# Causal self-attention inside a decoder layer: two fp32r parts in paired 64-row halves, masks taken off the matmuls, query chunks outermost and last chunk first

## The diff under test

The q and k projections are split in two fp32r parts instead of three bf16 parts. Three products of parts are stacked on 48 rows, and two heads share the partitions: one in rows 0 to 63, the other in rows 64 to 127. The negated maxima are two rows more (50). The mask matmuls are gone: for the maxima the diagonal tile is reduced by one VectorE instruction that adds the mask tile, and after the exponential GpSimd zeroes the masked part of the diagonal blocks before the value matmul. Values are kept for all heads with their column of ones, so the copy of each group's values is gone. All groups are loaded at the start of the phase, the loop is unrolled, the order is all groups of the last chunk, then all of the one before it, and so on, and one planned order made with cost figures replaces the old plan.

```diff
-Q_PART = [0, 1, 2, 0, 1, 0]
-K_PART = [0, 0, 0, 1, 1, 2]
-KROWS = HD * len(Q_PART)
-MROWS = KROWS + 3
+HR = 2
+HALF = P // HR
+KROWS = 3 * HD
+MROWS = KROWS + 2
...
-        parts = ph.sb("parts", [P, SLOTS, 3, CH], BF16)
-        rem = ph.sb("rem", [P, SLOTS, CH])
+        parts = ph.sb("parts", [P, SLOTS, 2, CH], F32R)
...
+            def remainder(n):
+
+                dve.wait_ge(hi_ready, n + 1)
+                dve.tensor_tensor(parts[:, n % SLOTS, 1, :], banks[:, QB + n % 3, :], parts[:, n % SLOTS, 0, :], ALU.subtract)\
+                    .then_inc(lo_ready, 1)
...
+def chunk_order():
+
+    return [(g, qc) for qc in reversed(range(NC)) for g in range(NG)]
...
+            sp.dma_start(future[:, :], io["future"]).then_inc(future_in, 16)
+            load(0, 0, NC, stack_in[0])
+            sp.wait_ge(ones_set, 1)
+            for r in range(HR):
+                sp.dma_start(kst[r * HALF + KROWS:r * HALF + MROWS, :].bitcast(F32).rearrange("a (n t) -> a n t", t=CH),
+                             ones[:, :].bitcast(F32)).then_inc(ones_in, 16)
             sp.dma_start(wout[:, :, :], io["woutT"].rearrange("(k p) f -> p k f", p=P)).then_inc(wout_in, 16)
+            for g in range(1, NG):
+                load(g, 0, NC, stack_in[g])
+            for ci, (g, qc) in enumerate(chunks):
+                sp.wait_ge(ring_read, ring["rows", ci] + 1)
+                own = query(g, 0, qc * CH)
+                for r in range(HR):
+                    sp.dma_start(qst[r * HALF + KROWS:r * HALF + MROWS, own:own + 2 * CH].bitcast(F32)
+                                 .rearrange("a (n t) -> a n t", t=P),
+                                 nrow[r * NU:(r + 1) * NU, ci % 2, :].bitcast(F32)).then_inc(nm_in[ci % 2], 16)
...
-                if diagonal:
-                    last = pe.matmul(out[:, width - P:width], identb[:, :], mask_qk[:, :], start=False, stop=True)
-                return last
...
+                rows = rows_of(h, KROWS)
+                return pe.matmul(banks[:, bank, 0:width], qst[rows, at(query(g, h, qb * P), P)],
+                                 kst[rows, at(query(g, h, c * CH), width)], start=True, stop=True)
...
-                    if diagonal:
-                        last = pe.matmul(out[:, 0:P], identb[:, :], mask_kq[:, :], start=False, stop=True)
+                    rows = rows_of(h, MROWS)
+                    last = pe.matmul(banks[:, S + h, off:CH], kst[rows, at(query(g, h, kb * P), P)],
+                                     qst[rows, at(query(g, h, qc * CH + off), CH - off)], start=True, stop=True)
...
+                if diagonal_step(k):
+                    pe.wait_ge(masked, masks_to[k + 1])
...
+                for pair in range(2):
+                    pool.wait_ge(exp_done, 2 * k + pair + 1)
+                    own = prob[:, k % 3, 2 * pair:2 * pair + 2, off:off + P]
+                    pool.affine_select(out=own, in_=own, pattern=[[0, 2], [1, P]], compare_op=ALU.is_ge, fill=0.0,
+                                       base=0, channel_multiplier=-1).then_inc(masked, 1)
...
+                if u not in junk_of:
+                    return dve.tensor_reduce(out, banks[:, bank, 0:width], AX.X, ALU.max)
+                n = junk_of[u]
+                if n >= 2:
+                    dve.wait_ge(ring_read, ring["max", diagonal_tiles[n - 2]] + 1)
+                return dve.tensor_tensor_reduce(junk[:, n % 2, 0:width], banks[:, bank, 0:width], future[:, CH - width:CH], 1.0,
+                                                NEGBIG, ALU.add, ALU.max, out)
```

More of the change, by code:

```diff
@@ L339, in causal_steps @@
     return [(qc, kb, max(kb - BPC * qc, 0) * P) for qc in range(NC) for kb in range(BPC * (qc + 1))]
[L342 to L394, removed]
@@ new lines, in chunk_order, with __init__, weave, ring_cost @@
+def chunk_order():
+    return [(g, qc) for qc in reversed(range(NC)) for g in range(NG)]
+class Plan:
+    RING = 3
+    SLOTS = 3
+    AFTER = 4
+    def __init__(self):
+        self.chunks = chunk_order()
+        self.tiles, self.steps, self.last_tile, self.first_step, self.last_step = [], [], {}, {}, {}
+        for ci, (g, qc) in enumerate(self.chunks):
+            for qb in range(qc * BPC, (qc + 1) * BPC):
+                for c in range(qc + 1):
+                    for h in range(HG):
+                        self.tiles.append((ci, qb, c, min(CH, (qb + 1) * P - c * CH), h))
+            self.last_tile[len(self.tiles) - 1] = ci
+            self.first_step[ci] = len(self.steps)
+            self.steps += [(ci, kb, off) for q, kb, off in causal_steps() if q == qc]
+            self.last_step[ci] = len(self.steps) - 1
+        self.order = []
+        self.weave()
+        self.ring = {item: n for n, item in enumerate(i for i in self.order if i[0] in ("max", "rows", "out"))}
+    def weave(self):
+        pe = dve = act = 0.0
+        bank_free, pair_free, slot_free = [0.0] * self.RING, [0.0] * 2, [0.0] * self.SLOTS
+        rows_ready, exp_end, value_end, copied = {}, {}, {}, {}
+        maxima = [("max", u) for u in range(len(self.tiles))]
+        score, value, ring_n = 0, 0, 0
+        due, outs, ocopies, splits = [], [], [], []
+        def ring_cost(item):
+            return 100 + 1.04 * self.tiles[item[1]][3] if item[0] == "max" else 250 if item[0] == "rows" else 800
+        while maxima or due or outs or ocopies or value < len(self.steps):
+            head = None
+            if due and (due[0][0] <= 0 or not maxima):
+                head = due[0][1]
+            elif outs and (copied[outs[0][1]] <= pe or not maxima):
+                head = outs[0]
+            elif maxima:
+                head = maxima[0]
+            choices = []
+            if score < 2 * len(self.steps):
+                k, pair = score // 2, score % 2
+                ci = self.steps[k][0]
+                if ci in rows_ready and k <= value + self.SLOTS - 1 and not (ocopies and k > self.last_step[ocopies[0]] + 2):
+                    choices.append((max(pe, pair_free[pair], rows_ready[ci]), 0, "score"))
+            if head:
+                ready = max(pe, bank_free[ring_n % self.RING])
+                if head[0] == "out":
+                    ready = max(ready, copied[head[1]])
+                choices.append((ready, 1, "ring"))
+            if value < len(self.steps) and (value, 1) in exp_end:
+                ci, kb, off = self.steps[value]
+                before = copied.get(ci - 1, 0.0) if kb == 0 else 0.0
+                if not (kb == 0 and ci >= 1 and ci - 1 not in copied):
+                    choices.append((max(pe, exp_end[value, 1], before), 2, "value"))
+            if not choices:
+                ci = ocopies.pop(0)
+                self.order.append(("ocopy", ci))
+                act = max(act, value_end[self.last_step[ci]]) + 600
+                copied[ci] = act + 100
+                outs.append(("out", ci))
+                continue
+            start, _, kind = min(choices)
+            pe = start
+            if kind == "score":
+                k, pair = score // 2, score % 2
+                ci, kb, off = self.steps[k]
+                self.order.append(("score", k, pair))
+                pe += 80 + (CH - off) * 0.6
+                done = value_end.get(k - self.SLOTS, 0.0)
+                act = max(act, pe + 60, done) + 200 + 1.667 * (CH - off)
+                pair_free[pair] = act + 60
+                masked = 900 if kb >= BPC * self.chunks[ci][1] else 100
+                exp_end[k, pair] = act + masked
+                score += 1
+                if ocopies and (value_end[self.last_step[ocopies[0]]] <= act or (pair and k == self.last_step[ocopies[0]] + 2)):
+                    ci = ocopies.pop(0)
+                    self.order.append(("ocopy", ci))
+                    act = max(act, value_end[self.last_step[ci]]) + 600
+                    copied[ci] = act + 100
+                    outs.append(("out", ci))
+            elif kind == "value":
+                ci, kb, off = self.steps[value]
+                self.order.append(("value", value))
+                pe += 30 + (CH - off) * 2.05
+                value_end[value] = pe + 100
+                if value == self.last_step[ci]:
+                    ocopies.append(ci)
+                value += 1
+            else:
+                if head[0] == "rows":
+                    due.pop(0)
+                    while splits:
+                        self.order.append(splits.pop(0))
+                elif head[0] == "out":
+                    outs.pop(0)
+                else:
+                    maxima.pop(0)
+                self.order.append(head)
+                pe += 250 if head[0] == "max" else 450
+                dve = max(dve, pe + 60) + ring_cost(head)
+                bank_free[ring_n % self.RING] = dve + 60
+                ring_n += 1
+                if head[0] == "rows":
+                    rows_ready[head[1]] = dve + 2700
+                if head[0] == "max":
+                    if splits:
```

(130 more changed lines are left out.)

330 lines of the change are left out of this document (85 added, 245 removed).

## What the kernel has to compute

```python
# T = 2048 tokens of 256 features, 16 heads of 16; float32 throughout
x = x + attn(layernorm(x))        # the part that the change touches
x = x + cross_attention(layernorm(x), ctx_1024)
x = x + expert_ffn(layernorm(x))

def attn(x):
    q, k, v = split(x @ w_qkv.T)                       # 16 heads of 16
    att = einsum('bhqd,bhkd->bhqk', q, k) * 16 ** -0.5
    att = where(causal, att, -inf)
    out = einsum('bhqk,bhkd->bhqd', softmax(att), v)
    return out @ w_out.T + b_out
```

## Where the time went without the edit

| what | value |
|---|---|
| kernel time, median of 3 | 1327.33 us |
| span of the profiled execution | 1328.6 us |
| TensorE matmul busy | 1139.3 us (86%) |
| VectorE busy | 913.7 us (69%) |
| ScalarE busy | 709.4 us (53%) |
| attention phase in the trace | about 61 to 582 us |

### One profiled run, no edit

How to read it: one execution, slowest core, us unless ns; L and a number is a source line. 1 busy time by engine, 2 the same in 40 slices (tenths; PEclk the granted TensorE clock), 3 DMA queues, 4 the chain that set the end, 5 groups by cost and what they waited for, 6 DMA issues and landing times. The chain is left out here.

```text
span 1328.6 us, 22410 instructions
## 1 busy us (share of the span) xinstructions
PE 1139.3 (86%) x7177; PEld 626.2 (47%) x7177; DVE 913.7 (69%) x1744; ACT 709.4 (53%) x861; POOL 229.6 (17%) x145
## 2 busy tenths in 40 slices
PE   5758999999799999984799998977398998989896
PEld 4623333333233333243699997966243333333334
DVE  7679988888578888229565554659747666666664
ACT  3503556665456566853333332223397888878781
POOL 0170000000000000025400000213523332323331
PEclk9959999999899999996899999886589999999998
DMA  4655104200700000031100000026200000000001
GB/s 125 180 81 82 16 2 63 34 1 2 98 2 2 2 1 1 1 117 52 42 0 0 0 0 9 1 64 130 48 1 1 0 0 0 0 0 0 0 0 64
DMA packets 29703, 40.69 MB, mean 31 GB/s; under 512 B 6145, under 2 KB 22657, under 8 KB 29537
## 3 DMA queue, kind: packets, MB, share of 16 engines
q1 hardware_dynamic: 28944, 39.41, 14.2%
q0 software_dynamic: 688, 0.33, 0.2%
HBM read 25.17 MB, written 8.39 MB: 25 GB/s over the span
## 5 line engine op out<-in xcount | busy, mean ns | idle before, releaser
L652 DVE TENSOR_REDUCE att_pmax<-att_banks 128x1 f32<-128x512 f32 (+3 forms) x640 | 352.1, 604 | 70.7 <-PE att_banks L530 41.9
L632 ACT ACTIVATE att_prob<-att_banks 128x1024 f32<-128x1024 f32 (+3 forms) x320 | 276.0, 895 | 227.0 <-PE att_banks L573 123.2
L530 PE MATMUL att_banks<-att_kst,att_qst 96*128 (+4 forms) x640 | 214.0, 363 | 47.3 <-DMA att_kst<-scratch_qk_parts 19.4
L569 PE MATMUL att_banks<-att_qst,att_kst 99*128 (+4 forms) x640 | 178.8, 352 | 1.5 <-ACT att_prob L632 0.6
L1552 PE MATMUL ffn_banks<-keep_stack,keep_w 96*128 (+1 forms) x512 | 164.3, 444 | 2.5 <-PEq L105 2.4
L1660 DVE SCALAR_TENSOR_TENSOR keep_v<-ffn_banks,keep_b,ffn_wide 128x512 f32<-128x512 f32 x128 | 95.9, 750 | 92.6 <-PE ffn_banks L1571 91.3
L530 PEld LDWEIGHTS att_banks<-att_kst,att_qst 96*128 96x128 bf16 (+1 forms) x640 | 60.8, 98 | 206.5 <-issue 103.3
L1538 POOL TENSOR_TENSOR keep_v<-keep_v 128x1024 f32<-128x1024 f32 x48 | 114.4, 2383 | 233.8 <-DVE keep_v L1660 233.8
L584 PE MATMUL att_banks<-att_prob,att_vg 128*32 128x512 f32 (+3 forms) x1280 | 149.2, 543 | 4.9 <-ACT att_osb L641 4.9
L1628 ACT ACTIVATE keep_attn<-ffn_banks,keep_b 128x1024 f32<-128x1024 f32 x128 | 135.4, 1110 | 32.5 <-PE ffn_banks L1552 30.6
L1628 ACT ACTIVATE ffn_hid<-ffn_banks,keep_b 128x1024 f32<-128x1024 f32 x128 | 135.6, 1110 | 30.8 <-PE ffn_banks L1552 27.6
(11 more groups left out here) (241 smaller groups left out, 1923.8 us busy)
## 6 DMA issues: line engine op xcount, KB each, us to landing
scratch_qk_parts<-qkv_parts SPq DMA_DIRECT2D x32, 192.0 KB, 3.1
att_kst<-scratch_qk_parts SPq DMA_DIRECT2D x18, 256.0 KB, 14.9
keep_stack<-route_th SPq DMA_DIRECT2D x32, 128.0 KB, 2.4
att_qst<-scratch_qk_parts SPq DMA_DIRECT2D x3, 768.0 KB, 9.5
qkv_x<-in_x SPq DMA_DIRECT2D x4, 512.0 KB, 7.9
keep_x<-in_x SPq DMA_DIRECT2D x4, 512.0 KB, 8.3
keep_stack<-route_tl SPq DMA_DIRECT2D x16, 128.0 KB, 2.4
out<-keep_x SPq DMA_DIRECT2D x4, 512.0 KB, 2.9
```

What stands on the lines that cost most here:

```text
L530: last = pe.matmul(out, qst[0:KROWS, at(query(r, h, qb * P), P)], kst[0:KROWS, at(query(r, h, c * CH), width)], start=True, stop=not diagonal)
L569: last = pe.matmul(out, kst[0:MROWS, at(query(g, h, kb * P), P)], qst[0:MROWS, at(query(g, h, qc * CH + off), CH - off)], start=True, stop ...
L632: act.activation(prob[:, s % 3, heads, off:CH], banks[:, 2 * pair:2 * pair + 2, off:CH], ACT.Exp, scale=SCALE).then_inc(exp_done, 1)
L652: return dve.tensor_reduce(pmax[:, n, c:c + 1], banks[:, bank, 0:width], AX.X, ALU.max)
```

## Forecast, written ahead of the run

VectorE was taken to bound the attention phase: 425 us plus 20 at the start and 12 at the tail, some 457 against 521, gain 64, less 12 given back; 1275 us expected, range 1240 to 1315.

## On the chip

Change in run time: +10.6%.

The changed kernel took 1467.53 us (median of 4 runs, 1463.78 to 1476.43) against 1327.4 us before. The ratio is 1.1056, with a 95% interval of 1.1013 to 1.1098: 140 us slower, where 52 us faster had been forecast.

A forecast was written before the change was run, and what follows sets the result against it.

The forecast's parts named there:

- the tail after the last row maximum: End of the attention phase: about 12 us after the last maximum, short because the smallest chunks come last.
- 425 had been forecast: VectorE's stretch of the attention phase: about 390 us of work at an estimated 91% busy, so 425 us.
- the first tile starts about 20 us after the phase begins: Start of the attention phase: the first tile waits for a whole group's load, about 20 us at 139 GB/s.
- two later losses together: Attention phase: first maxima rows queued behind 9 MB of loads, plus GpSimd's masking near the end; about 12 us given back.
- GpSimd's masking: Diagonal-heavy end of the attention phase: a new link before the values, sharing the 12 us given back.
- TensorE drops behind VectorE: Attention phase: with about 470 mask matmuls gone and two heads side by side, VectorE instead of TensorE sets the time.
- 91% busy: VectorE in the attention phase: estimated busy share, below full because each instruction pays for a semaphore.
- the 390 forecast: VectorE's work: 352.1 us of reductions, about 16 for masked ones, 20 for splits, turned maxima and output scaling.
- The pairing of heads: TensorE in the attention phase: two heads in separate row halves can run side by side; no separate size given.
- The masked reduction: 256 diagonal reductions on VectorE become two-input instructions: 750 ns at full width, some 65 ns more each, about 16 us.
- 107 us if it ran at half the rate: Strongest way to slower (0.13 in all): 256 half-rate masked reductions on VectorE add about 107 us, kernel about 1380 us.
- a smaller danger: TensorE's clock falls, as in the 0.66 stretch, once it waits for VectorE; no size or chance of its own.

## Looking back

### Why the prediction was wrong

**The main cause is the order that the new plan fixes, not the cost of any instruction.** The prediction summed VectorE's work, took the rest to run beside it, and gave 12 us to the tail after the last row maximum. That tail is the step that failed first: in the changed kernel the last maximum ends at 520 us and the attention phase at 717, a tail of 197 us. The planner holds back the next score and the next value until the last chunk's output is copied, and plans that copy only when nothing else is left; so after step 65 of 160 it puts 315 tiles for maxima in a row. In the trace VectorE has 169.00 of the 179 us from 345 to 524 us while ScalarE has 3.33, and then ScalarE has 153.94 of the 195 us to 719 us while VectorE has 8.56. With that one rule of the planner mended, the same instructions in another order took 1360.56 instead of 1467.53 us: 107 us. From the first tile to the last maximum the changed kernel took 421 us, and 425 had been forecast; that is chance, since for 179 us of it VectorE had no steps beside it.

**The start was priced too low.** The prediction said that the first tile starts about 20 us after the phase begins, when a group's load has landed, and gave 12 us to two later losses together, the first maxima rows in the queue behind the loads and GpSimd's masking. In the trace the first tile started 39 us after the phase began at 60 us: it waited until the rows of ones behind that load had landed. The first scores waited 18.3 us more for maxima rows that stood behind the loads of three other groups. With the wait for the ones moved to the first score, and two loads put after the first rows, the first tile started after 23 us, near the 20 forecast for the load alone, and the kernel took 1321.8 us, another 39 us less. The two repairs, of the planner and of the start, together give 146 us, somewhat more than the 140 us by which the change was slower.

**"TensorE drops behind VectorE", at 91% busy, failed also with both repairs.** In that repaired kernel the stretch from the first tile to the last maximum is 470 us, and in the kernel before it was 471; 425 had been forecast. VectorE's work was not the reason: it is 367 us there, less than the 390 forecast, and so it is busy 78%. TensorE is busy 445.66 of the 470 us by its records, and VectorE waits some 92 us for score tiles. So TensorE did not drop behind. The reason given for the 91%, that each instruction pays for a semaphore, is shown by no run: seven plain reductions of 512 columns in a row took 4.28 us, 0.61 us each, less than the 684 ns recorded for one. The rest of the phase is 23 us at the start and 24 at the end, against 8 and 43 in the kernel before, and 20 and 12 in the forecast. So of the 47 us by which it misses the forecast, 45 lie in the stretch of the maxima; 3 at the start and 12 at the end are balanced by the 12 that had been given back. The repaired kernel's gain is thus 4 to 10 us (ratio 0.9949, 0.9925 to 0.9973) instead of 52.

Four measurements bear on why VectorE still waited for TensorE, and none isolates a cause. Filler matmuls, recorded with 97.5 us in all, made the repaired kernel some 99 us longer, so its TensorE had no room to spare. Leaving the 512 mask matmuls out of the kernel before saved only about 10 us (ratio 0.9916, 0.9894 to 0.9938), so taking them away was worth less than their full time. Each tile for a maximum now loads its weights in fp32r, 190 ns at full clock where the bf16 load took 97, behind the wait for a free bank. And the granted clock from 160 to 500 us is 0.88 instead of 0.98.

**The pairing of heads was right.** That two heads in separate row halves run side by side shows in the trace: two such score matmuls of 512 columns take 0.50 us at full clock, and 0.73 us in the same half. With both heads of a pair put in the same 64 rows the repaired kernel took 1374.26 instead of 1321.8 us, 52 us more.

**The masked reduction was right, and over-priced.** The prediction gave it 16 us, and 107 us if it ran at half the rate. Neither came. The 256 masked reductions with the reads of their results kept VectorE busy for 113.9 us in the changed kernel; the 256 plain ones of the same widths in the kernel before come to 112.4 us (32.0, 24.1 and 15.7 us for the three narrow widths, and 64 of 448 shares of 284.1 us). That is 1.5 us more. Both figures count overlapping records once, which is also why 640 reductions of 604 ns make 352.1 us of busy time and not 387. The 107 us were too high as well: by the four widths (684, 550, 417 and 283 ns) 128 columns more take 134 ns, so twice the time per column would have added an estimated 86 us.

**GpSimd's masking was no cost.** TensorE waited for it 1.7 us in all.

**The clock was named as a smaller danger, and came in part.** It was 0.51 in the 179 us of maxima alone, where it cost little, since VectorE was 94% busy. In the repaired kernel it falls to 0.50 at most chunk borders. Two tries did not settle its price. Filler matmuls at the borders did not hold it up and made the kernel some 99 us slower. Spreading the tiles between the steps held it at 0.97 from 160 to 440 us, with VectorE at 85%, but in the profiled run it then fell for 60 us, and the median of 1318.06 us is not told apart from 1321.8. The four runs of that kernel went from 1309.47 us at a mean granted clock of 0.900 to 1336.89 us at 0.870, so a lower clock goes with a longer time, though this does not show which brings the other. How much of the missing 47 us between the repaired kernel and the forecast belongs to the clock, and how much to weight loads and to waits between engines, stays open.

### What to carry to other kernels

When a change brings a new plan or schedule, the largest sum of one engine's work is only a lower bound: list the order that the plan gives and look for the longest run of one kind of work, before pricing a single instruction. A greedy planner whose rule "when nothing else can be planned" frees a held resource will first use up everything that isn't held. And in a DMA queue that serves both bulk loads and the small rows that the next step waits for, count the megabytes issued ahead of the small one. Last, do not multiply a recorded instruction time by a count: start to start, the reductions here came every 0.61 us where one is recorded as 0.684.

### What was unexpected of the hardware

- The masked maximum is recorded as two instructions: one of 685 ns at 512 columns, as fast as the plain reduction (684 ns) though it reads a second operand, and an 83 ns read of the accumulator. In back-to-back runs the next one starts before the read of the last has ended, 0.61 us after the last one's start, just as the plain ones do.
- TensorE at 1.2 GHz with 48-row fp32r tiles still fed VectorE to 94% (169.00 of 179 us, clock 0.51), as long as almost nothing else ran on it.
- In the kernel with the maxima spread between the steps the clock fell to 1.2 GHz and stayed there for 60 us, with TensorE busy 59.32 of them by its records. This is one execution, the longest of four. The kernel with fillers shows it too, 0.50 from 228 to 232 us with TensorE busy 4.00 of 4. The Trainium skill, "TensorE: Matmul & The Clock Gate", section "What's actually happening", ties the lower level to how busy the engine has been; here the busy time by the profile's records was no guide to it. The records overlap and their ends are modelled, so how densely the array really worked is not shown by them.
